# A transformer layer's first barrier: which loads, fills and weight copies stand ahead of it

## The edit

- Stage 0 keeps 19 loads ahead of its barrier: the feed-forward weights and the hidden states on SyncE's queue (hidden states before `w_down`), and 13 loads for the first attention on ScalarE's queue.
- The other 13 loads are issued by SyncE after the first barrier; TensorE waits for them before the first output product, VectorE before the rotated weights, and SyncE before the second barrier.
- GpSimd's fills of `VB`, `KX`, `QX` and `HQ` move to the start of stage 1.
- VectorE's rotated weights and selector rows move to a planned time of 43.4 in stage 1.

```diff
+FIRST_LOADS, LATER_LOADS = 19, 13
...
-            sp.wait_ge(zeroed, 6)
...
             load(raw[:, 6:11, :], wu[64:704, :].rearrange("(c p) n -> p c n", p=P))
+            load_x(0)
             load(RAWD.rearrange("p (c n) -> p c n", n=HID), wd.rearrange("(c p) n -> p c n", p=P))
-            for block in (1, 2, 3):
-                load(WSH[:, :, 32 * block:32 * block + DS], wsh.rearrange(kpn, p=P))
-                for dst in (BSH, BSA):
-                    load(dst[32 * block:32 * block + DS, :], bsh.rearrange("(p a) -> p a", a=1))
-            for dst, src in ((WV, wv), (WO, wo), (WKV, wkv), (WQ, wq), (WOB, wob)):
-                load(dst[:, :, :], src.rearrange(kpn, p=P))
+            sp.wait_ge(loaded, 16 * FIRST_LOADS)
+            close(0)
+            for dst, src in ((WO, wo), (WKV, wkv), (WQ, wq), (WOB, wob)):
+                load(dst[:, :, :], src.rearrange(KPN, p=P))
+            load(WKR[:, :, :, :].rearrange("p k w n -> p k (w n)"), wkr.rearrange(KPN, p=P))
+            load(WQR[:, :, :].rearrange("p w n -> p (w n)"), wqr)
+            load(SEL[:, :], sel4)
             load(WKD[0:RKV, :], wkd)
...
-            load_x(0)
-            sp.wait_ge(loaded, 16 * LOADS)
-            close(0)
+            sp.wait_ge(loaded, 16 * LATER_LOADS)
             close(1)
...
@@ GpSimd
-                for m in (IDF[:, :], IDB[:, :], IDH[:, :], TRI[:, :],
-                          VB[:, :, :, :, :].rearrange("p a t s d -> p (a t s d)"), KX[:, :, :], QX[:, :],
-                          WD[0][:, :, :], WD[1][:, :, :], HQ[:, :, :, :]):
+                for m in (IDF[:, :], IDB[:, :], IDH[:, :], TRI[:, :], WD[0][:, :, :], WD[1][:, :, :]):
...
+            def weights():
+                yield 0.0
+                for m in (VB[:, :, :, :, :].rearrange("p a t s d -> p (a t s d)"), KX[:, :, :], QX[:, :],
+                          HQ[:, :, :, :]):
+                    po.memset(m, 0.0).then_inc(rest_zeroed, 1)
...
@@ TensorE, att_a
+                        if qt == 0 and not before:
+                            pe.wait_ge(loaded, 16 * LATER_LOADS)
@@ ScalarE
+            def prologue():
...
+                act.wait_ge(zeroed, 6)
+                for block in (1, 2, 3):
+                    load(WSH[:, :, 32 * block:32 * block + DS], wsh.rearrange(KPN, p=P))
+                    for dst in (BSH, BSA):
+                        load(dst[32 * block:32 * block + DS, :], bsh.rearrange("(p a) -> p a", a=1))
+                load(WV[:, :, :], wv.rearrange(KPN, p=P))
+                load(BV[:, :], bv.rearrange("(a n) -> a n", a=1).broadcast_to([P, C]))
+                load(BO[:, :], bo.rearrange("(a n) -> a n", a=1).broadcast_to([P, C]))
+                load(DELTA[:, :], delta8)
@@ VectorE
             def prologue():
                 chain[0] = Chain(dve, vec_chain)
-                dve.wait_ge(loaded, 16 * LOADS)
-                dve.wait_ge(consts, 1)
+                chain[0].go(ve.memset(NMA[:, :, :], 0.0))
+
+            def rotated_weights():
+                dve.wait_ge(loaded, 16 * LATER_LOADS)
+                dve.wait_ge(rest_zeroed, 6)
...
+                yield WT_START + 18 * WT_STEP
+                rotated_weights()
```

More of the change, by code:

```diff
@@ L25 @@
 HCH = ((0, 128), (128, 128), (256, 96))
+FIRST_LOADS, LATER_LOADS = 19, 13
+KPN = "(k p) n -> p k n"
 STACK_DMAS = 10
@@ L302, in build @@
         zeroed = psem("zeroed")
+        rest_zeroed = psem("rest_zeroed")
         consts = psem("consts")
@@ L516, in close @@
                 sp.drain().then_inc(released[p % 2], 1)
-            n_load = [0]
             def load(dst, src):
-                n_load[0] += 1
                 sp.dma_start(dst, src).then_inc(loaded, 16)
@@ L574, in group_phase @@
                 close(p)
-            sp.wait_ge(zeroed, 6)
-            kpn = "(k p) n -> p k n"
             raw = RAWG.rearrange("p (c n) -> p c n", n=C)
@@ L592, in _ @@
             load(WQD[:, :], wqd)
-            load(WKR[:, :, :, :].rearrange("p k w n -> p k (w n)"), wkr.rearrange(kpn, p=P))
-            load(WQR[:, :, :].rearrange("p w n -> p (w n)"), wqr)
             load(COS[:, :], cosT)
             load(SIN[:, :], sinT)
-            load(BV[:, :], bv.rearrange("(a n) -> a n", a=1).broadcast_to([P, C]))
-            load(BO[:, :], bo.rearrange("(a n) -> a n", a=1).broadcast_to([P, C]))
             load(GKV[0:RKV, :], gkv.rearrange("(p a) -> p a", a=1))
-            load(DELTA[:, :], delta8)
-            load(SEL[:, :], sel4)
-            assert n_load[0] == LOADS - 1, n_load
-            load_x(0)
-            sp.wait_ge(loaded, 16 * LOADS)
-            close(0)
+            sp.wait_ge(loaded, 16 * LATER_LOADS)
             close(1)
@@ L640, in prologue @@
                 ch.go(po.memset(BSA[0:8, :], 1.0))
-                for a in range(2):
-                    ch.go(po.memset(VB[:, a, :, :, DH:DH + 1], 1.0))
                 ch.wait()
@@ L647, in prologue @@
                 po.memset(NM2[:, :, :], 0.0).then_inc(consts, 1)
+            def weights():
[3 more added lines that the diff above has]
+                    po.memset(m, 0.0).then_inc(rest_zeroed, 1)
+                pool.wait_ge(rest_zeroed, 4)
+                for a in range(2):
+                    po.memset(VB[:, a, :, :, DH:DH + 1], 1.0).then_inc(rest_zeroed, 1)
             def attend(g, _):
@@ L733, in ff @@
                                              spread(scale, HH // BLK), ALU.mult).then_inc(hq_parts, 1)
-            whole_program(pool, {"attend": attend, "att_a": att_a, "ff": ff, "project": project}, prologue)
+            whole_program(pool, {"attend": attend, "att_a": att_a, "ff": ff, "project": project,
+                                 "weights": weights}, prologue)
         @block.tensor
@@ L1134, in _, with load @@
             ac = nc.scalar
+            def prologue():
+                def load(dst, src):
+                    act.dma_start(dst, src).then_inc(loaded, 16)
+                act.wait_ge(zeroed, 6)
[7 more added lines that the diff above has]
+                load(DELTA[:, :], delta8)
             def weights():
@@ L1279, in _ @@
             whole_program(act, {"attend": attend, "att_a": att_a, "out_b": out_b, "ff": ff, "latents": latents,
-                                "project": project, "weights": weights}, lambda: None)
+                                "project": project, "weights": weights}, prologue)
         @block.vector
@@ L1358, in prologue @@
                     chain[0].go(ve.tensor_copy(KX[0:32, s, :], SEL[:, s:s + 1].broadcast_to([32, T])))
-                chain[0].go(ve.memset(NMA[:, :, :], 0.0))
             def weights():
@@ L1567, in _ @@
                                 "latents": latents, "project": project, "weights": weights}, prologue)
-LOADS = 32
 A_, B_, F_ = "L0_attn_a_", "L0_attn_b_", "L0_ffn_"
```

## The program it belongs to

```python
x = L0_attn_a_hidden_states                      # (8, 1024, 256), float32
x = x + attn_a(layernorm(x), W_share, b_share, Wv, bv, Wo, bo)   # 16 heads, shared 16-wide q = k, causal
x = x + ffn(layernorm(x), w_gate, w_up, w_down)  # weights and inputs quantised to FP4 in blocks of 16
x = x + attn_b(layernorm(x), W_kv, g_kv, W_kdec, W_vdec, W_q, W_qdec, W_krope, W_qrope, W_o)  # causal, rotary part
x = x + ffn(layernorm(x), w_gate, w_up, w_down)
...
def apply_rope(x, cos, sin):
    x1, x2 = x[..., :d2], x[..., d2:]
    return x * cos + concatenate([-x2, x1], -1) * sin
```

## The kernel as it stood

| what | value |
|---|---|
| median of three runs | 4488.04 us (4486.74 to 4490.07) |
| profiled execution: time, span | 4500.98 us, 4499.1 us |
| busy share of the span: TensorE, VectorE, GpSimd, ScalarE | 78%, 61%, 39%, 34% |
| bytes in the first 48 us, one hardware queue | 6.61 MB |
| loads that stay ahead of the first barrier, KB | gate, up, down 704 each; hidden states 1024; WV 256; BV, BO 128 each; WSH 3 x 16; the rest about 1 |
| fills of VB, KX, QX, HQ on GpSimd | 1.81 + 3.52 + 0.95 + 1.38 us |

### Profiler output for the unedited kernel

The page is one execution under the profiler, slowest core; times in us unless marked ns, Lnnn a source line. Parts: engine busy times, 40 slices in busy tenths (PEclk is TensorE's granted clock), DMA queues, the critical chain, the costliest instruction groups (busy, mean ns, idle before and its releaser), DMA issues.

```text
span 4499.1 us, 58196 instructions
## 1 busy us (share of the span) xinstructions
PE 3524.9 (78%) x20618; PEld 1878.5 (42%) x20618; DVE 2765.2 (61%) x6542; ACT 1547.2 (34%) x3130; POOL 1747.9 (39%) x2542
## 2 busy tenths in 40 slices
PE   3668877888877887788877887778877788778876
PEld 2433434444444444344343443434444344434334
DVE  5735574865838657495656756476573865849437
ACT  1213333333333433233332333433333333324342
POOL 2521153541626335262443514444152532616216
PEclk8778988899988999899988998989988899989887
DMA  1012011121011210202102011112101121020210
GB/s 59 1 36 71 22 34 35 35 64 36 3 36 34 64 36 3 69 1 64 36 3 69 25 42 36 31 39 64 27 12 36 33 64 36 3 65 5 64 29 10
DMA packets 96906, 160.58 MB, mean 36 GB/s; under 512 B 13904, under 2 KB 33232, under 8 KB 95568
## 3 DMA queue, kind: packets, MB, share of 16 engines
q1 hardware_dynamic: 96592, 156.60, 13.9%
HBM read 81.05 MB, written 58.72 MB: 31 GB/s over the span
## 4 chain that ended last, share of the span: by engine, by line
PE 37%; DVE 25%; POOL 14%; issue 11%; ACT 6%; DMA 4%; SPq 1%; POOLq 0%; DVEq 0%; another core or an unknown queue 0%; ACTq 0%
DVE NM L1392 7%; PE PS L1098 5%; POOL HQ L732 4%; PE PS L964 3%; PE PS L789 3%; DMA BIG<-content_parts_d 3%; PE PS L855 2%; PE PS L824 2%; PE PS L1037 2%; PE PS L825 2%; POOL SC L726 2%; ACT XN L1164 2%; DVE ST L1307 2%; PE PS L1103 2%; PE PS L807 2%
## 5 line engine op out<-in xcount | busy, mean ns | idle before, releaser
L1152 ACT ACTIVATE BIG<-PS 128x512 f32<-128x512 f32 (+3 forms) x1536 | 701.1, 488 | 861.0 <-PE PS L825 857.9
L1392 DVE TENSOR_REDUCE NM<-PS 128x1 f32<-128x512 f32 (+3 forms) x1536 | 800.6, 546 | 122.3 <-PE PS L810 105.2
L807 PE MATMUL PS<-BIG 128*128 128x512 f16 (+3 forms) x1536 | 491.0, 352 | 309.1 <-DVE NM L1392 212.6
L824 PE MATMUL PS<-BIG 128*128 128x512 f16 (+3 forms) x1536 | 515.7, 343 | 109.8 <-ACT BIG L1152 50.1
L964 PE MATMUL PS<-WGU_hi,SC 128*128 128x352 f16 x2048 | 487.0, 329 | 63.7 <-DVE SC L1509 47.0
L658 POOL TENSOR_SCALAR_AFFINE_SELECT BIG<-BIG 128x512 f32<-128x512 f32 x256 | 183.0, 715 | 876.9 <-ACT BIG L1152 875.7
L825 PE MATMUL PS<-QX,KX 128*128 128x512 f16 (+3 forms) x1536 | 511.2, 340 | 0.0
L682 POOL TENSOR_TENSOR SC<-SC 128x512 f32<-128x512 f32 x128 | 162.1, 1267 | 833.7 <-DVE SC L1551 833.7
L807 PEld LDWEIGHTS PS<-BIG 128*128 128x128 f16 x1536 | 150.5, 100 | 587.6 <-DVE NM L1392 412.8
L726 POOL TENSOR_TENSOR SC<-SC 128x352 f16<-128x352 f32 x256 | 238.5, 932 | 336.2 <-DVE SC L1345 326.6
L789 PE MATMUL PS<-BIG,VB 128*32 128x512 f32 (+3 forms) x3072 | 351.5, 532 | 18.3 <-POOL BIG L658 17.4
(11 more groups left out here) (189 smaller groups left out, 6479.9 us busy)
## 6 DMA issues: line engine op xcount, KB each, us to landing
BIG<-rope_parts_d SPq DMA_DIRECT2D x192, 256.0 KB, 3.9
rope_parts_d<-SC SPq DMA_DIRECT2D x128, 256.0 KB, 2.4
BIG<-content_parts_d SPq DMA_DIRECT2D x128, 128.0 KB, 5.7
XU<-n_L_attn_a_hidden_states SPq DMA_DIRECT2D x8, 1024.0 KB, 5.8
content_parts_d<-SC SPq DMA_DIRECT2D x64, 128.0 KB, 2.5
XV<-XU SPq DMA_DIRECT2D x8, 1024.0 KB, 4.6
out_y<-XV SPq DMA_DIRECT2D x8, 1024.0 KB, 5.0
content_parts_d<-CLQ SPq DMA_DIRECT2D x32, 128.0 KB, 2.6
```

What stands on the lines that cost most here:

```text
L807: last = mm(o[:, 0:w], q[:, s, qt * P:(qt + 1) * P], kk[:, s, k0:k1], start=True, stop=not diagonal)
L824: mm(o[:, 0:q1 - q0], kk[:, s, kt * P:(kt + 1) * P], q[:, s, q0:q1], start=True, stop=False)
L1152: ac.activation(PT[:, n % 2, s, 0:q1 - q0], ring(u, kind)[:, 0:q1 - q0], ACT.Exp, scale=SCALE_B).then_inc(e_done, 1)
L1392: ve.tensor_reduce(out, o[:, 0:k1 - k0], AX.X, ALU.max, negate=True).then_inc(m_done, 1)
```

## Expected

The prediction took the start to be bounded by the bytes of the loads ahead of the first barrier. Sum: 4488.0 - 16.7 at the start + 2.5 for the rotated weights = 4473.8 us, between 4467.5 and 4480.5.

## On the chip

About level: a run takes 0.19% less time than it did.

| | before | after |
|---|---|---|
| median of 22 runs each | 4489.52 us (4485.24 to 4502.73) | 4482.53 us (4473.59 to 4493.57) |
| profiled execution: span | 4499.1 us | 4488.5 us |
| mean granted TensorE clock of that execution | 0.895 | 0.895 |

The ratio is 0.9981 with a 95% interval of 0.9973 to 0.9990: 8.5 us less (0.0019 x 4489.52), between 4.5 and 12.1. The gain is real, but only about as large as the 0.2% line, and smaller than the 14.2 us that were forecast.

What follows compares the result with a forecast made beforehand.

Steps and rivals of the forecast that it cites:

- What bounds the start: Before the first barrier: the load queue is limited by bytes, not by issuing, moving 6.61 MB at 272 GB/s.
- The gain at the start: First barrier: the first stretch begins near 15.5 us instead of 32.16, so 16.7 us are gained.
- the loads land between 12.7 and 15.5 us, and I take 14.9: Ahead of the first barrier: landing of the 19 kept loads, 13.9 us of traffic at the mean rate, 11.1 at 340 GB/s.
- The weights behind the last scaling: End of stage 1: VectorE's 3.5 us of rotated weights delay the addition to about 132.0, giving back 2.5 us.
- The middle of the stage: Stage 1 up to the end of the last scaling: no change of length entered the sum.
- After the second barrier: Everything behind the second barrier, from stage 2 to the end: keeps its length.
- The way to slower: Start of stage 1: fills hold VectorE, 7.7 us plus 3.5 of weights against 6 gained, 4493 us; slower had chance 0.03.

## Review

### Why the prediction was wrong in size and right in direction

The main cause of the measured outcome: the first stage began 15.2 us earlier (16.97 against 32.16 us), because 3.79 MB instead of 6.61 MB and no VectorE work stood ahead of the first barrier, and the traffic began at 1.9 us instead of 3.7; and 3.6 us of that were given back at the end of the same stage (4.60 to 8.18 us from the last scaling to the next stage), because the rotated weights (and the selector rows, 3.5 us on VectorE in all) stood there on the path. With these operations spread over the gaps in which VectorE waits for products, the end took 4.66 us again, and the kernel ran 16.2 us under the one before (10.8 to 21.1) instead of 8.5 (4.5 to 12.1).

- **What bounds the start: right.** The barrier waited for bytes, not for issuing. With all 19 first loads on one queue, so that the last was issued 2.9 us later, the stage began at 17.04 us against 16.97 on two queues. The second queue that the change brings is worth nothing that these executions show.
- **The gain at the start: mis-sized, 16.7 forecast, 15.2 measured.** The step that failed: "the loads land between 12.7 and 15.5 us, and I take 14.9". The last one landed at 16.54, beyond even the late end; the barrier behind it then took 0.4 us instead of 0.6. The rates were taken from a long stretch of traffic and from its best slices. But this set had a thin end: the traffic was all but over at 14.4 us, and the last landing came about 2 us later. From 1.9 us, where the traffic begins (1.6 had been forecast), to 16.54 us, 3.79 MB are 259 GB/s, below the 272 of the longer set.
- **The weights behind the last scaling: right in place, mis-sized in price, 2.5 forecast, 3.6 measured.** The delay of the addition was forecast well: it starts 3.40 us after the scaling instead of 1.06, or 2.3 us later. What was left out is TensorE. It stood idle for 2.94 us, and the granted clock over the end of the stage was 0.66 instead of 1.00: the stretch mixes the two levels, 2.4 GHz before the wait (1.00) and 1.2 GHz after it (0.50), and the last four products took 2.07 us instead of 1.13. When six unused products filled the wait, the clock stayed at 1.00, the last ones took 1.13 us and the end of the stage 6.92 us instead of 8.18. The Trainium skill, TensorE: Matmul & The Clock Gate, section "What's actually happening", has it that "the default state is throttled, and activity releases the throttle"; these two traces agree, 2.07 us after a wait and 1.13 after work. But 3.6 us is the price in one execution. In three other kernels with the same operations at this place the addition was as late (3.40 us), and the end of the stage took 7.15, 7.56 and 7.97 us, so the price was 2.6 to 3.6 us in the four: the clock did not fall at the same moment. With the first loads issued in another order it was still 1.00 when the last products began behind the same wait, and fell in the midst of them (1.30 us for the four). The forecast of 2.5 us is close to the part that all four share.
- **The middle of the stage: forecast unchanged, 0.7 us longer in the profiled execution (97.03 us against 96.34, up to the end of the last scaling).** The fills and the later loads did not do this directly: they were over some 11 us into the stage, and the products of TensorE that begin 28.7 us into it begin there in all eight traces (28.67 to 28.69 us). All but 0.1 us of the spread arises in the 13 to 14 us behind that, up to VectorE's first reduction of scores (42.40 us into the stage before, 43.00 after), and it goes with TensorE's granted clock there: 13.09 us at 0.89, 13.75 at 0.82 (before), 14.35 at 0.79 (after) and 14.40 at 0.79. Why that clock differs, and whether the change has a part in it, stays open.
- **After the second barrier: forecast unchanged, right.** 4366.3 us against 4366.0 in two executions of the same mean clock.
- **The way to slower (the moved fills hold VectorE, and only 6 us are gained at the start): did not happen.** GpSimd's 7.7 us of fills ran beside VectorE's first passes, and each of those kept its length (the first 3.09 us in both). The operation of 176 columns took 4.45 us before and after; beside it runs GpSimd's 6.50 us addition of a bias, which the change does not touch.

The traced terms account for the profiled pair: 15.2 - 0.7 - 3.6 = 10.9 us at the second barrier and 10.6 in the spans (4499.1 less 4488.5). The timed 8.5 us hold this inside their interval; the 2.1 us between them are not resolved, and no cause is claimed for them. Single executions of the changed kernel lie much further apart, from 4473.6 us at a mean clock of 0.898 to 4493.6 at 0.894. The forecast sum of 14.2 us was outside the interval.

Three figures of the forecast were a little off without a consequence: the 19 loads add up to 3,697 KB by the table of loads, not 3,692; the best slices before the change reach 387 GB/s, not 375; and the later loads had 71 us until the first output product, not some 80.

### What to carry to other kernels

Work moved out of a start-up that everything waits for is gained only if it lands in a gap: here the same eight operations cost 2.6 to 3.6 us behind the last scaling and nothing that the traces can tell from their spread in the gaps between the scalings. A delay that lets TensorE stand idle can cost more than its own length (here 2.3 us of delay came to 2.6 to 3.6), so price the slower products behind the wait too, as a range. And to forecast when a set of loads is through, add its thin end (about 2 us here) to bytes over rate, and do not count on a second queue where the bytes set the time.

### What the runs showed of the hardware

- The rest of the execution from stage 2 on, the same instructions in all eight traces but for the numbers of their lines, took from 4351.1 to 4376.7 us, and went with the mean granted clock: 4351 and 4352 us at 0.899 and 0.898, 4355 at 0.897, 4363 to 4366 at 0.895, 4377 at 0.894. This spread of 26 us is larger than the change; the effect could be read to a tenth of a microsecond only from marks inside one stage.
- A wait of about 3 us on TensorE did not always cost the same: the last four products took 1.30, 1.71 and 2.07 us in traces with the same wait of 2.93 or 2.94 us. In the changed kernel the granted clock fell inside the wait (0.95 over 116.10 to 116.60 us, 0.50 from there); with the other order of loads it was 1.00 until 118.60 us, deep in the last products, and 0.50 from 118.80.
- Six unused products of 2.75 us in all made the end of the stage 1.3 us shorter than in the changed kernel's execution (8.18 to 6.92 us) and shorter than in the three others with the same wait (7.15 to 7.97 us); the granted clock over that stretch was 1.00.
- The issue of a small load took from 0.44 to 1.62 us on ScalarE's queue while other loads were under way.
